# Each send of rows to the expert slots waits for the one ahead of it

## What was changed

Each send waits until the one ahead of it in its round (k = 0 or k = 1) has landed. The semaphores are those that the sends already raised, 16 for each. The first send of each round has no such wait.

```diff
@@ def send(s, k, t)
                 if t % (SIZE[s] // 2) == 0:
                     pool.wait_ge(row_ready, 4 * s + 2 * k + h + 1)
+                if k:
+                    pool.wait_ge(s_second[s], 16 * t)
+                elif t % (SIZE[s] // 2):
+                    pool.wait_ge(s_first[s][h], 16 * (t - h * SIZE[s] // 2))
+                elif t:
+                    pool.wait_ge(s_first[s][0], 16 * t)
                 pool.indirect_dma_start(
                     out=slots[GROUP[s]], out_offset=bass.IndirectOffsetOnAxis(ap=pos_u[:, s, q:q + 1], axis=0),
                     in_=z2[int(s > 0)][:, STAGES[s][0] % HT + t, :], in_offset=None,
```

## The program it belongs to

```python
x = x + jnp.tanh(g_xattn[0]) * xattn(layernorm(x), ctx)          # 16 heads, 77 keys
x = x + jnp.tanh(g_ffn[0]) * moe(layernorm(x))
...
logits = x2 @ router_w
probs = jax.nn.softmax(logits, axis=-1)
top_p, top_e = jax.lax.top_k(probs, K)                           # K = 2 of E = 8
...
h = gelu(xd @ w_in[e] + b_in[e])                                 # e: the expert of the row
y = (h @ w_out[e] + b_out[e]) * sp[:, None]
out = jnp.zeros((T, Dm), x.dtype).at[st].add(y)
```

## Baseline

| | before |
|---|---|
| time, median of three | 328.0 us |
| profiled execution, its own time | 329.92 us |
| its span on the core | 328.1 us |
| mean granted TensorE clock | 0.892 of full speed |
| TensorE matmuls, busy | 264.5 us (81%) |
| VectorE, busy | 159.0 us (48%) |
| GpSimd, busy | 151.5 us (46%) |
| ScalarE, busy | 130.3 us (40%) |
| sends from z2a and z2b, busy | 15.9 + 15.4 us, 32 instructions |

### Profiler output for the unedited kernel

The page is one execution under the profiler, slowest core; times in us unless marked ns, Lnnn a source line. Parts: engine busy times, 40 slices in busy tenths (PEclk is TensorE's granted clock), DMA queues, the critical chain, the costliest instruction groups (busy, mean ns, idle before and its releaser), DMA issues.

```text
span 328.1 us, 5824 instructions
## 1 busy us (share of the span) xinstructions
PE 264.5 (81%) x1802; PEld 233.1 (71%) x1802; DVE 159.0 (48%) x503; ACT 130.3 (40%) x305; POOL 151.5 (46%) x184
## 2 busy tenths in 40 slices
PE   8788699989899987758978758999719999929920
PEld 4674577878779864547968748999619999929920
DVE  3876845256624369622167073394103333315754
ACT  4246234332462610302534035756124666615510
POOL 8749692854880200377201706335753444414530
PEclk9689879999999999795996957799967999978995
DMA  7800187274320000031410242234423442792355
GB/s 250 284 2 1 61 323 239 73 254 143 103 64 2 0 0 3 32 108 69 138 40 3 96 144 83 80 98 131 132 94 98 108 124 78 261 316 68 129 186 167
DMA packets 25742, 37.60 MB, mean 115 GB/s; under 512 B 3401, under 2 KB 22858, under 8 KB 25618
## 3 DMA queue, kind: packets, MB, share of 16 engines
q1 hardware_dynamic: 21842, 20.93, 21.4%
q0 software_dynamic: 3744, 10.24, 8.6%
q10 hardware_dynamic: 128, 6.05, 5.2%
HBM read 24.88 MB, written 18.39 MB: 132 GB/s over the span
## 4 chain that ended last, share of the span: by engine, by line
PE 41%; issue 19%; DVE 16%; POOL 13%; ACT 4%; another core or an unknown queue 3%; DMA 3%; SPq 0%; POOLq 0%; DVEq 0%; ACTq 0%
PE pV L1213 13%; POOL y_rows L551 10%; PE pG L1213 8%; PE pS L1313 6%; PE pM L1213 5%; DVE mx L842 3%; PE pM L1275 3%; DVE st L798 2%; POOL slots L543 2%; DMA yc<-y_rows 1%; PE pS L1536 1%; PE pG L1247 1%; PE pS L1564 1%; DMA x_sb<-in_x 1%
## 5 line engine op out<-in xcount | busy, mean ns | idle before, releaser
L551 POOL DMA_INDIRECT y_rows<-y_sb,dst_i x46 | 45.7, 993 | 59.9 <-ACT y_sb L763 54.0
L1137 DVE TENSOR_TENSOR hT_lo<-pS,hT_hi 128x256 fp32r<-128x256 f32 x46 | 19.5, 424 | 68.8 <-ACT hT_hi L757 46.6
L1213 PE MATMUL pV<-vb,prob 123*128 123x136 f32 (+1 forms) x320 | 43.3, 289 | 1.4 <-DVE c_sb L856 1.4
L1213 PEld LDWEIGHTS pV<-vb,prob 123*128 123x128 f32 (+1 forms) x320 | 41.0, 198 | 4.1 <-issue 2.1
L619 ACT ACTIVATE prob<-pS 123x512 f32<-123x512 f32 (+1 forms) x40 | 22.3, 596 | 50.0 <-PE pS L1313 41.8
L750 ACT ACTIVATE h_sb<-pM 128x256 f32<-128x256 f32 x46 | 17.7, 385 | 35.6 <-PE pM L1213 20.4
L1564 PE MATMUL pS<-cst,h_sb 128*128 128x128 f32 x92 | 19.5, 296 | 15.2 <-DVE hT_lo L1137 10.9
L842 DVE TENSOR_REDUCE mx<-pM 128x4 f32<-128x308 f32 x56 | 24.1, 472 | 11.3 <-PE pM L1275 10.0
L1275 PE MATMUL pM<-kb_hi,qT_hi 128*128 128x308 f32 x64 | 21.1, 385 | 9.4 <-DVE mx L842 7.6
L543 POOL DMA_INDIRECT slots<-z2a,pos_u x16 | 15.9, 991 | 27.3 <-DVE pos_u L1046 22.9
L1213 PE MATMUL pM<-win_hi,xT_hi 128*128 x92 | 28.0, 304 | 0.0
(11 more groups left out here) (206 smaller groups left out, 673.2 us busy)
## 6 DMA issues: line engine op xcount, KB each, us to landing
xg<-slots SPq DMA_DIRECT2D x46, 128.5 KB
slots<-in_empty ACTq DMA_DIRECT2D x1, 3983.5 KB, 15.1
yc<-y_rows SPq DMA_DIRECT2D x14, 256.0 KB, 4.2
x_sb<-in_x SPq DMA_DIRECT2D x4, 512.0 KB, 7.3
stage<-in_w_in SPq DMA_DIRECT2D x8, 256.0 KB, 2.7
stage<-in_w_out SPq DMA_DIRECT2D x8, 256.0 KB, 2.7
out<-x_sb SPq DMA_DIRECT2D x8, 256.0 KB
slots<-in_empty ACTq DMA_DIRECT2D x1, 1927.5 KB, 8.4
```

The lines of the kernel that those rows point to most:

```text
L551: pool.indirect_dma_start(out=y_rows[int(j >= JB)], out_offset=bass.IndirectOffsetOnAxis(ap=dst_i[:, j:j + 1], axis=0), in_=y_sb[:, j % YR ...
L1137: nc.vector.tensor_tensor(hT_lo[:, j % 2, :], pS[:, 1, 0:D], hT_hi[:, j % 2, :].bitcast(F32), ALU.subtract).then_inc(h_lo, 1)
L1213: last = nc.tensor.matmul(out, l, r, start=(n == 0), stop=(n == len(pairs) - 1))
```

## Expected

The prediction took the landing of stage 0's rows to set the time, since TensorE works in order. It summed 328.0 + 14 (stage 0) - 9 (stage 2's stall) + 1 (output loads) = 334 us, range 326 to 341 us.

## Measured

Run time went up by 6.3%.

The changed kernel takes 349.81 us, the median of 10 runs (346.75 to 354.62), beside 328.2 us (326.81 to 330.5, 10 runs) for the kernel before: a ratio of 1.0626 [1.0577, 1.0674], some 6.3% slower. (Ratios and their intervals leave disturbed runs out, the medians do not.) The profiled execution took 350.76 us, with a span of 348.9 us, against 328.1 us, at a mean granted TensorE clock of 0.881 against 0.892.

The account below looks back on a forecast made before the run.

Parts of the forecast that it names:

- Stage 0 costs 14 us: Stage 0's sends: fourteen gain a wait, 2.8 us from send to send; first expert transpose at 181, not 167.02 us: 14 us lost.
- Stage 1's longer sends cost nothing either way: Stage 1's sends: six waits add 9 us, against some 10 us of slack, of which the stall returns 5; nothing counted.
- The freed stall at stage 2 gives 9 us back: Stage 2's sends: a send alone leaves a gap for what is queued; the stall's end gives about 9 us, clock regained.
- The held scatters delay the output loads by 1 us: After stage 2, which ends later: scatters pile up and hold the output loads perhaps 1 us longer.
- The way to the other side: Rival: sends alone land in 2.2 us, stage 0 loses about 6 us, both stalls vanish: some 324 us; faster 0.17.

## Afterwards

### Why the prediction was right in direction and wrong in size

The main cause of the measured 349.8 us against 328.2 us is the pace of sends that go one at a time. A send started every 1.27 us before and starts every 2.99 us after the change, so the last of stage 0's sixteen starts 43.2 instead of 22.1 us behind the first. TensorE works in order and meets the delay twice. GpSimd works out numbers for the layer norm of the next four tiles between its eleventh and its twelfth send; ScalarE waits 14.69 us for them, and TensorE 14.49 us for ScalarE. TensorE then waits 6.04 us more for the slot rows. The rows come last, so they set the first expert tile's transpose, 16.5 us later, counted from the first send. The late layer norm alone would make it some 10.5 us late, an estimate from 16.5 less 6.04 us; no run moved it. With the waits in stage 0 alone the kernel took 343.7 us (ratio 1.0435 [1.033, 1.054]), about two thirds of the loss. That it is the pace and not the waiting was shown by letting two sends be in flight: 20 of 26 waits remained, the pace went back to 1.5 us, and the kernel took 320.9 us, 3.4% less than before.

**Stage 0 costs 14 us: right, and the largest term.** The prediction had taken 2.8 us from send to send and the first expert transpose at 181 us; they were 2.99 and 181.73 us. That execution's first send happened to be 1.8 us earlier, so counted from it the term was 16.5 us, 2.5 us more than said. That the 14 us fit is in part luck: with the waits in stage 0 alone the first tile was 16.5 us late too, but 2.5 us of it had come back by tile 8, and the span ended 14.0 us later. The way through the layer norm was not in the prediction; it changed nothing in the sum, as the rows came last. The Trainium skill, in "DMA: Bandwidth & Descriptors", section "Anatomy of one DMA — SWDGE (gpsimd) path", says that a DMA issued by GpSimd costs a fixed 2.0 us or so, most of it the wait for the last write to be confirmed, and in addition its bytes at 436 GB/s. By that rule 128 rows of 1,028 bytes would be an estimated 2.3 us. The trace has 2.48 to 2.58 us from start to landing for the last three sends of stage 0, 2.4 to 3.0 us and a median of 2.7 us over all 32, so somewhat more than the rule, and 0.27 us more to the next start.

**Stage 1's longer sends cost nothing either way: mis-sized, 4 to 6 us.** The prediction had set 9 us of waiting against 10 us of slack and a freed stall. The sends spread over 20.3 us instead of 9.2, so by 11.1 us. The slack was nearer 8 us: the first load of stage 1 was issued at 191.16 us before and tile 8 transposed at 201.59 us, which is 10.4 us, but 2.7 us of it is the load itself (216.79 to 219.45 us in the changed kernel). TensorE then stood 8.08 us for the rows of tile 8. Tile 8 came another 3.2 us later in the changed kernel, and another 1.2 us had gathered by tile 19. With the waits in stages 1 and 2 the kernel took 336.6 us and with those in stage 2 alone 332.1 us, which leaves about 4 us for stage 1. Laid beside the kernel with the waits in stage 0 alone, the changed kernel's tiles 8 and 19 come 5.7 and 6.2 us later.

**The freed stall at stage 2 gives 9 us back: this is the step that failed.** It had counted on 9 us with the clock regained. The stall did leave the sends, as forecast. But during stage 2's slow sends GpSimd holds back the scatters, and it then puts twelve of them out back to back, 1.27 us apart. In them ScalarE stood still again, 7.44 and 1.75 us, and TensorE 10.12 us, where it had been 7.86 us. From tile 19 to tile 34 TensorE took 45.4 us, against 44.5 us before: nothing came back, nor did the clock, at a mean of 0.881 against 0.892. With the waits in stage 2 alone a like stall, 6.8 us of ScalarE's and 7.8 us of TensorE's, came in the scatters behind the sends, and the kernel took 332.1 us, 1.4% above before, not below. The prediction had seen the scatters pile up, yet charged them only with 1 us of delay and not with the stall that it had itself read in two such runs of GpSimd's DMAs. With the scatters put between the slow sends the kernel took 346.4 us: the long stall fell into short ones, and about 3 us came back by the ratios, whose intervals overlap.

**The held scatters delay the output loads by 1 us: about right.** The last step, from tile 34 to the end, added 0.9 us.

So the sum of 14 - 9 + 1 should have read 16.5 + 4.4 + 0.8 + 0.9, less 1.8 us of an early first send: 20.8 us, the difference of the two spans. The 9 us that did not come back at stage 2 are the largest part of the miss, and stage 1's 4.4 us the next.

**The way to the other side** had a send alone landing in 2.2 us, stage 0 losing about 6 us, and both stalls vanishing. By the prediction's own sum, with 0.25 us to issue, 2.2 us would still lose some 9 us in stage 0. The first did not happen at any send, 2.4 to 3.0 us being what the trace has; the second happened at the sends and was undone behind them.

### What to carry to other kernels

A wait for each DMA's landing is not a small fence: it turns the issue pace (1.27 us here) into the full round trip (2.99 us here), and in a chain of many sends that ends in a barrier for another engine, the difference times the number of sends arrives there, less the slack. Two in flight kept nearly the whole pace here and still shortened the stalls. Look too at what else the issuing engine does between its DMAs: here a layer norm's numbers came late with them. When a change removes a stall from a run of DMAs, look at the run that it creates behind it: here the twelve scatters that were held back came out as a burst, and the stall came with them.

### What the runs showed of the hardware that was not expected

The stall beside a run of GpSimd's indirect DMAs at stage 1 is not a backlog of their data. This is the DMA view of the kernel before, from 180 to 189 us, inside ScalarE's wait of 9.46 us (busy share of the DMA engines in tenths, in 40 slices, then GB/s, then queues):

```profile
DMA  0005910008800039300078000029300069000029
...
DMA packets 311, 0.88 MB, mean 98 GB/s; under 512 B 96, under 2 KB 96, under 8 KB 311
...
q0 software_dynamic: 311, 0.88, 27.7%
```

Between two sends the DMA engines stand empty, and the queues that carry instructions ("q8 instruction", "q14 instruction") have no packet in these 9 us; their last ones lie between 178 and 180 us. The Trainium skill, in "Runtime: NRT & Kernel Launch", section "Instruction fetch mechanics", says that instructions are fetched in blocks of 16 KiB over a DMA queue of the sequencer's own; if a missing block were the cause, it should show as a packet that ends with the stall, and none does here. What the runs do show is how long ScalarE's waits for something remote were, and beside which sends and scatters:

| run of GpSimd's DMAs | ScalarE's waits of over 0.45 us |
|---|---|
| 16 sends 1.27 us apart, before, stage 0 | 7.90 us |
| 8 such sends, before, stage 1 | 9.46 and 0.78 us |
| 8 such sends, waits in stage 0 alone, stage 1 | 0.81 us |
| 8 such sends and 3 scatters, before, stage 2 | 1.03, 5.32 and 3.17 us |
| 12 scatters behind slow sends, changed kernel | 7.44 and 1.75 us |
| 5 scatters: before; changed kernel | 0.47 us; none |
| 5 scatters: waits in stage 0 alone; two in flight | 2.54 us; 2.55 us |
| sends two at a time, stages 0; 1; 2 with 5 scatters | none; 2.9 us in three; 8.1 us in four |
| sends one at a time, changed kernel, all stages | none |

So long runs of DMAs go with long stalls, but the length of the run is not all. Beside eight sends back to back TensorE stood 3.67 us in the kernel before and 0.74 us with the waits in stage 0 alone, where the trace lays ScalarE's wait of 7.38 us to TensorE and only 0.81 us to something remote; and five scatters held ScalarE for nothing or for 2.5 us. Nor is all of a wait the stall. Of the 9.46 us, TensorE was still at work for most of the first five, since the matmuls that ScalarE waited for ran only at 183.63 to 184.63 us; TensorE itself stood still for 3.67 us there:

```profile
190.41 0.66 PE L1564 MATMUL pS<-cst,h_sb 128*128 128x128 f32 x2 [3.67 <-issue]
```

Nor is it ScalarE alone: at stage 0's sends VectorE waited 6.40 us for something remote, up to 146.67 us. Which part of the chip they wait for stays open: the trace calls it remote, and no experiment here isolated it.

With two sends in flight the first expert tile came 3.2 us earlier, counted from the first send, although its rows were sent 1.3 us later. The stall at stage 0's sends is what went: ScalarE's 7.90 us, with TensorE 3.96 us behind it before, are not in that trace. It is missing as well in the changed kernel, where nothing came of it because the slot rows were later still.
